# Constants moved into the first attention's block, finer first transfers, and that attention's steps in another order

## The edit

The first block is gone: its work is passed into the attention's block as functions. GpSimd makes the identities, the small constants and the head mask first, the window mask after the first batch's norm, and the rest after the second's. VectorE makes the masks, then takes the first statistics; its memsets come between the norm's steps. The tokens come in three transfers instead of two, the last one issued once the k and q weights have landed; the weights count on two semaphores. ScalarE loads its activation table ahead of its first use. In the units, the maxima are turned before the next scores (except in each third unit), projections move to other places, values come before the turned scores in even units, and VectorE's reciprocal and norm come before the shift. A small block behind the attention is folded into it.

```diff
-    PLAN = [[(1, "k")], [(1, "q")], [(-1, "o")], [(1, "v"), (2, "x")]]
+    START = [[], [], [], [(1, "v")]]
+    MID = [[], [(1, "k")], [(-1, "o")], []]
+    END = [[(1, "q")], [], [], [(2, "x")]]
...
-        if u + 1 < units:
-            turns += [("s", u + 1, r) for r in range(GROUPS)]
-        turns += [("m", u, 0)] + [("e", *e) for e in plan(u)] + [("p", u, r) for r in range(GROUPS)]
+        turns += [("e", *e) for e in of(START, u)]
+        first = [("s", u + 1, r) for r in range(GROUPS)] if u + 1 < units else []
+        turns += first + [("m", u, 0)] if u % UNITS == 2 else [("m", u, 0)] + first
+        turns += [("e", *e) for e in of(MID, u)] + [("p", u, r) for r in range(GROUPS)] + [("e", *e) for e in of(END, u)]
...
             @block.vector
             def _(eng):
-                for i in range(2):
-                    eng.memset(v_s[i][:, :, :, :], 0.0).then_inc(cleared, 1)
-                for i in range(UNITS):
-                    eng.memset(tops[i][:, :, :], 0.0).then_inc(cleared, 1)
+                eng.wait_ge(consts, prologue["heads_made"])
...
                 norm(0, 0)
+                for i in range(UNITS):
+                    eng.memset(tops[i][:, :, :], 0.0).then_inc(tops_cleared, 1)
                 norm(0, 1)
-                for s, v in x_landed[1:]:
-                    eng.wait_ge(s, v)
+                for i in range(2):
+                    eng.memset(v_s[i][:, :, :, :], 0.0).then_inc(cleared, 1)
                 norm(1, 0)
...
                 norm(1, 1)
+                prologue["vector"](eng)
+                eng.wait_ge(tops_cleared, UNITS)
                 for r in range(GROUPS):
                     maximum(0, r)
...
-                    shift(u)
-                    for r in range(GROUPS):
-                        if u + 1 < units:
-                            maximum(u + 1, r)
-                        if whole and r == 1:
-                            out(*whole)
-                    for e in plan(u):
-                        take(*e)
                     if b + 2 < B and u % UNITS == 1:
                         norm(b + 2, 0)
-                    if b + 2 < B and u % UNITS == 2:
+                    if b + 2 < B and u % UNITS == 3:
                         norm(b + 2, 1)
+                    shift(u)
+                    if whole:
+                        out(*whole)
+                    if u + 1 < units:
+                        for r in range(GROUPS):
+                            maximum(u + 1, r)
+                    for e in of(MID, u):
+                        take(*e)
...
             @block.scalar
             def _(eng):
-                eng.wait_ge(built, 10)
+                prologue["weights"](eng)
+                eng.preload_act_table(ACT.Exp)
...
-                for b in range(2):
-                    spread(b)
-                for s, v in w_landed:
-                    eng.wait_ge(s, v)
+                prologue["heads"](eng)
+                spread(0)
+                prologue["window"](eng)
+                spread(1)
+                prologue["others"](eng)
+                eng.wait_ge(*rest_landed)
...
                 for u in range(units):
+                    k = u % UNITS
+                    for e in of(START, u):
+                        make(*e)
+                    if k != 2:
+                        turn_tops(u)
                     if u + 1 < units:
                         scores(u + 1)
-                    turn_tops(u)
-                    for e in plan(u):
+                    if k == 2:
+                        turn_tops(u)
+                    for e in of(MID, u):
                         make(*e)
+                    if k % 2 == 0 and u:
+                        values(u - 1)
                     turned_scores(u)
-                    if u:
+                    if k % 2 == 1:
                         values(u - 1)
+                    for e in of(END, u):
+                        make(*e)
...
+        def vector_constants(eng):
+            for m in (wq3, wk3, wv3):
+                eng.memset(m[:, :, :], 0.0).then_inc(cleared, 1)
+            eng.memset(zero[:, :, :], 0.0).then_inc(cleared, 1)
+            eng.memset(half_ones[:, :, :], 0.0).then_inc(halves, 1)
...
+        def first_weights(eng):
+            for dst, w in ((wk0, "wk0"), (wq0, "wq0")):
+                eng.dma_start(dst[:, :, :], tiled(a[w])).then_inc(w0_landed, 16)
+            for dst, w in ((wv0, "wv0"), (wo0, "wo0")):
+                eng.dma_start(dst[:, :, :], tiled(a[w])).then_inc(w0_rest, 16)
+            eng.dma_start(bo0[:, :], a["bo0"].unsqueeze(0).to_broadcast([P, D])).then_inc(w0_rest, 16)
+
+        def first_tokens(eng):
+            for s, t0, t1 in ((x_first, 0, QT_N), (x_second, QT_N, 2 * QT_N), (x_rest, 2 * QT_N, TILES)):
+                if s is x_rest:
+                    eng.wait_ge(w0_landed, 32)
+                eng.dma_start(X[:, t0:t1, :], x_v[:, t0:t1, :]).then_inc(s, 16)
...
-        with nc.Block() as block:
-            @block.scalar
-            def _(eng):
-
-                eng.wait_ge(w1_landed, W1)
-                eng.activation(bq1s[:, :], bq1[:, :], ACT.Copy, scale=16 ** -0.5).then_inc(bias_scaled, 1)
-                eng.wait_ge(bias_scaled, 1)
+        def scale_bias(eng):
+            eng.wait_ge(w1_landed, W1)
+            eng.activation(bq1s[:, :], bq1[:, :], ACT.Copy, scale=16 ** -0.5).then_inc(bias_scaled, 1)
+            eng.wait_ge(bias_scaled, 1)
```

More of the change, by code:

```diff
@@ L688, in attention_crossed, with attention_banded @@
         nc.all_engine_barrier()
-def attention_banded(nc, name, env, q_scale, wq, wk, wv, wo, bo, x_landed, w_landed, other_loads):
+def attention_banded(nc, name, env, q_scale, wq, wk, wv, wo, bo, x_landed, qk_landed, rest_landed, prologue, other_loads, epilogue):
     X, ident, neg_half, eps = env["X"], env["ident"], env["neg_half"], env["eps"]
+    consts = prologue["consts"]
     DH, GROUPS, UNITS = 16, 4, 4
@@ L703, in attention_banded, with of @@
     BANKS = 7
-    PLAN = [[(1, "k")], [(1, "q")], [(-1, "o")], [(1, "v"), (2, "x")]]
+    START = [[], [], [], [(1, "v")]]
+    MID = [[], [(1, "k")], [(-1, "o")], []]
+    END = [[(1, "q")], [], [], [(2, "x")]]
     FIRST, REST = ["x", "k", "q"], [(0, "v"), (1, "x")]
     units = B * UNITS
-    def plan(u):
-        return [(u // UNITS + n, e) for n, e in PLAN[u % UNITS] if 0 <= u // UNITS + n < B]
+    def of(table, u):
+        return [(u // UNITS + n, e) for n, e in table[u % UNITS] if 0 <= u // UNITS + n < B]
     def part(u):
@@ L752, in attention_banded @@
         rsum, o_t = sb("rsum", [P, S]), sb("o_t", [P, 2, S])
-        built, cleared = sem("built"), sem("cleared")
+        built, cleared, tops_cleared = sem("built"), sem("cleared"), sem("tops_cleared")
         stats_done, var_done, veps_done, rstd_done, xn_done = (sem(n) for n in ("stats", "var", "veps", "rstd", "xn"))
@@ L797, in _ @@
             def _(eng):
+                prologue["tokens"](eng)
                 other_loads(eng)
@@ L819, in norm @@
                     if half == 0:
+                        if b < len(x_landed):
+                            eng.wait_ge(*x_landed[b])
                         for q, t in enumerate(tiles):
@@ L869, in out @@
                     eng.tensor_tensor(o_t[:, c, :], ps_o[:, 0:S], rsum[:, :], ALU.mult).then_inc(o_out, 1)
-                for s, v in x_landed[:1]:
-                    eng.wait_ge(s, v)
                 norm(0, 0)
+                for i in range(UNITS):
+                    eng.memset(tops[i][:, :, :], 0.0).then_inc(tops_cleared, 1)
                 norm(0, 1)
-                for s, v in x_landed[1:]:
-                    eng.wait_ge(s, v)
+                for i in range(2):
+                    eng.memset(v_s[i][:, :, :, :], 0.0).then_inc(cleared, 1)
                 norm(1, 0)
                 eng.wait_ge(built, 10)
-                eng.wait_ge(cleared, 2 + UNITS)
                 for e in FIRST:
@@ L917, in take @@
                     elif e == "q":
+                        eng.wait_ge(built, 10)
                         for v in range(2):
@@ L938, in _ @@
                 for u in range(units):
-                    for e in plan(u):
+                    for e in of(START, u) + of(MID, u):
                         take(*e)
@@ L942, in _ @@
                         exponential(u, r)
+                    for e in of(END, u):
+                        take(*e)
+                epilogue(eng)
             @block.gpsimd
@@ L1001, in make @@
                     else:
+                        eng.wait_ge(*(rest_landed if e == "v" else qk_landed))
                         wait_out(eng, b, "x")
@@ L1064, in _ @@
                     make(0, e)
+                eng.wait_ge(consts, prologue["window_made"])
                 scores(0)
@@ L1871, in decoder @@
         consts, cleared, halves, ctx_landed = sem("consts"), sem("cleared"), sem("halves"), sem("ctx_landed")
-        x_first, x_rest = sem("x_first"), sem("x_rest")
```

(89 more changed lines are left out.)

## What the kernel has to compute

```python
x = x + _L0_attn_ref(_layernorm(x), ...)       # banded attention: this is where the change acts
x = x + _L0_xattn_ref(_layernorm(x), ctx, ...)
x = x + _L0_ffn_ref(_layernorm(x), ...)        # 8 experts, top 2
x = x + _L1_attn_ref(_layernorm(x), ...)
x = x + _L1_xattn_ref(ctx, ctx, _layernorm(x), ...)
x = x + _L1_ffn_ref(_layernorm(x), ...)        # 8 experts, top 2
...
def _L0_attn_ref(x, W_qkv, W_proj, b_proj):    # x: 8 x 256 x 256, 16 heads of 16, float32
    qkv = (x @ W_qkv)...
    attn = einsum('bhqd,bhkd->bhqk', q, k) * scale
    attn = where(abs(i - j) <= 64, attn, -inf)
    out = einsum('bhqk,bhkd->bhqd', softmax(attn), v)
    return out @ W_proj + b_proj
```

## Baseline

| what | us |
|---|---|
| median of 3 runs (lowest, highest) | 1619.08 (1619.07, 1624.09) |
| the profiled execution's own time | 1630.61 |
| its span | 1628.9 |
| from the first scores (25.08) to the last values of the first attention (234.50) | 209.42 |
| TensorE busy in that stretch | 188.99 |
| VectorE busy in that stretch | 127.90 |
| first 256 KB of tokens, issue to landing | 3.6 |
| the other 1792 KB of tokens | 13.0 |
| the four first weights (q, k, v, o), issue to landing | 3.9, 7.1, 8.0, 8.5 |

### One profiled run, no edit

The page is one execution under the profiler, slowest core; times in us unless marked ns, Lnnn a source line. Parts: engine busy times, 40 slices in busy tenths (PEclk is TensorE's granted clock), DMA queues, the critical chain, the costliest instruction groups (busy, mean ns, idle before and its releaser), DMA issues. The chain is left out here.

```text
span 1628.9 us, 34750 instructions
## 1 busy us (share of the span) xinstructions
PE 1460.9 (90%) x11818; PEld 1175.9 (72%) x11819; DVE 737.9 (45%) x2088; ACT 618.7 (38%) x1716; POOL 488.3 (30%) x755
## 2 busy tenths in 40 slices
PE   4999978996599999969999999998799948999997
PEld 3666645664599999956777777776566638999997
DVE  4566645886233333324444444444278742222222
ACT  2333326652122222214455444544266413333342
POOL 2444441344222222222322323223124431222222
PEclk9999999997799999989999999999799858999999
DMA  9900002011133342330000000000301111443331
GB/s 313 330 19 2 2 7 109 31 54 59 34 87 86 85 132 43 84 73 1 1 1 1 1 0 2 1 1 0 110 14 41 54 53 34 134 98 88 92 86 30
DMA packets 79929, 97.60 MB, mean 60 GB/s; under 512 B 10539, under 2 KB 72851, under 8 KB 79827
## 3 DMA queue, kind: packets, MB, share of 16 engines
q1 hardware_dynamic: 64915, 77.85, 15.0%
q0 software_dynamic: 13680, 17.19, 6.1%
q10 hardware_dynamic: 1232, 1.18, 0.2%
HBM read 57.78 MB, written 39.59 MB: 60 GB/s over the span
## 5 line engine op out<-in xcount | busy, mean ns | idle before, releaser
L1329 POOL TENSOR_TENSOR L1a_prob<-L1a_prob,L1a_rtot 128x1024 f32<-128x1024 f32 x64 | 121.1, 1893 | 284.5 <-DVE L1a_rtot L1209 284.5
L1686 PEld LDWEIGHTS L0f_ps_h<-L0f_rows_t,L0f_w_up 128*128 128x128 f32 x1584 | 184.3, 194 | 11.7 <-issue 10.3
L1686 PE MATMUL L0f_ps_h<-L0f_rows_t,L0f_w_up 128*128 128x128 f32 x1584 | 185.9, 278 | 7.1 <-issue 7.1
L1747 ACT ACTIVATE L1f_hid<-L1f_ps_h,L1f_b_up 128x128 f32<-128x128 f32 x296 | 92.4, 363 | 166.3 <-PE L1f_ps_h L1686 166.3
L1686 PEld LDWEIGHTS L1f_ps_h<-L1f_rows_t,L1f_w_up 128*128 128x128 f32 x1184 | 139.4, 194 | 3.6 <-issue 1.8
L1686 PE MATMUL L1f_ps_h<-L1f_rows_t,L1f_w_up 128*128 128x128 f32 x1184 | 139.8, 277 | 1.4 <-ACT L1f_rows_t L1723 1.4
L1695 PE MATMUL L1f_ps_y<-L1f_w_down,L1f_hid 128*128 128x256 f32 x592 | 134.0, 379 | 0.3 <-ACT L1f_hid L1747 0.3
L1274 ACT ACTIVATE L1a_prob<-L1a_ps_s,L1a_nmax 128x256 f32<-128x256 f32 x256 | 118.2, 473 | 40.5 <-DVE L1a_nmax L1204 40.5
L1695 PEld LDWEIGHTS L1f_ps_y<-L1f_w_down,L1f_hid 128*128 128x128 f32 x592 | 109.6, 190 | 13.8 <-ACT L1f_hid L1747 0.5
L960 POOL TENSOR_SCALAR_AFFINE_SELECT L0a_prob<-L0a_prob 128x128 f32<-128x128 f32 (+1 forms) x256 | 78.8, 350 | 122.2 <-ACT L0a_prob L931 122.2
L1735 ACT ACTIVATE L0f_mid<-L0f_ps_h 128x256 f32<-128x256 f32 x72 | 27.6, 384 | 190.5 <-PE L0f_ps_h L1686 172.5
(11 more groups left out here) (337 smaller groups left out, 2778.8 us busy)
## 6 DMA issues: line engine op xcount, KB each, us to landing
expert_table<-zero SPq DMA_DIRECT2D x1, 16640.0 KB, 67.8
L0f_w_up<-in_w_dram SPq DMA_DIRECT2D x8, 1408.0 KB, 6.2
L1f_w_up<-in_w_dram SPq DMA_DIRECT2D x8, 1024.0 KB, 4.9
L1f_w_down<-in_w_dram SPq DMA_DIRECT2D x8, 1024.0 KB, 7.6
L0f_w_down<-in_w_dram SPq DMA_DIRECT2D x8, 768.0 KB, 8.2
L1f_rows<-expert_table SPq DMA_DIRECT2D x39, 130.0 KB, 2.3
L0f_rows<-expert_table SPq DMA_DIRECT2D x38, 130.0 KB
sums<-X SPq DMA_DIRECT2D x8, 256.0 KB, 2.1
```

Source lines behind the costliest of these rows:

```text
L1329: eng.tensor_tensor(v, v, r.unsqueeze(2).to_broadcast([P, 2 * QT_N, S]), ALU.mult).then_inc(norm_done, 1)
L1686: ins = eng.matmul(ps_h[:, c, o:o + P], w_up[par][:, t, w0:w0 + P], rows_t[:, t, :], start=(t == 0), stop=(t == DT - 1))
L1747: ins = eng.activation(hid[:, c, k * P:(k + 1) * P], ps_h[:, c, k * P:(k + 1) * P], ACT.Gelu, bias=b_up[par][:, 2 * c + k:2 * c + k + 1])
```

## Forecast, written ahead of the run

Bound by one chain through constants, first tokens, norm and projections before the first scores, then by TensorE in order; 9 + 14 + 0.5 = 23.5 us off 1619.1 gives about 1596 us, range 1589 to 1605.

## On the chip

The kernel now needs 1.4% less time.

| | before | after |
|---|---|---|
| time, median (lowest to highest) | 1619.07 us (1613.85 to 1624.09, 4 runs) | 1596.08 us (1595.48 to 1597.25, 4 runs) |
| ratio, 95% interval | | 0.9856 (0.9837 to 0.9876) |
| first scores begin | 25.08 us | 17.46 us |
| first scores to the end of the last values | 210.24 us | 197.04 us |
| from there to the next attention's first statistics | 6.83 us | 6.37 us |

Up to the first statistics of the second attention the two traces differ by 7.62 + 13.20 + 0.46 = 21.28 us. The profiled execution of before was one of its long ones (1630.61 us against a median of 1619.07), so the whole spans, 1628.9 and 1594.5 us, are not compared; the stretch of the first attention is.

The account below looks back on a forecast made before the run.

Parts of the forecast that it names:

- the terms of the sum: The forecast's three gains: 9 us at the start, 14 in the loop and 0.5 at the end, together 23.5 us.
- The start: Before the first scores: first statistics near 4.4 us, 7.9 sooner, and the table load's 1.28 saved; 9 us counted.
- VectorE's late constants: About 2.3 us of VectorE work ahead of the first maxima, which may give back some of the start's 9.2 us.
- The loop: In the units, turned scores wait 16.8 us for the next unit's maxima; the new order brings 14 us back.
- two helpers: Turning the maxima before the next scores moves most banks one place back; values matmuls fill the gap in even units.
- the ring: The order of PSUM banks; turned scores wait 16.8 us because their bank is freed by the next unit's maxima.
- The second helper: In even units, values matmuls now fill the gap before the turned scores; counted within the loop's 14 us.
- The end: Behind the last values: one block and its barrier go, about 0.5 us.
- The way to slower: In odd units the shift, behind reciprocal and norm, comes too late: 2.8 us in each of 16, 45 us; chance 0.03.

## Looking back

### Why the prediction was right

**The outcome.** 1596 us was forecast and 1596.1 measured, 23.0 us less than before. Two causes add: the constants and the table load taken off the path to the first scores (first scores 7.6 us sooner; the new start and end with the old order ran 7.9 us faster), and the new order of the units (13.2 us in the stretch from first scores to last values; the new order with the old start ran 14.2 us faster). The larger one rests on a single move, turning the maxima ahead of the next scores: done alone on the new start, it shortened the stretch from 210.0 to 199.3 us. That forecast and median agree within 0.1 us is luck, since the runs of before spread over 10 us and the terms of the sum were off by 1.4 and 0.8 us; that they agree within a few us is not, since the runs bear out each term in the main.

**The start, forecast 9 us, 7.6 in the two traces.** The statistics were to begin near 4.4 us and began at 4.26. The table load was to leave the path and did: the copy that had waited for it began 2.47 us after the first transposes before, and 1.13 us after. The Trainium skill, in ScalarE: Activation LUTs, section What ACT_TABLE_LOAD costs, gives about 1283 ns for the load, and both traces show 1.28 us; the drain of another 1380 ns that it adds for a switch of tables does not show in the 1.34 us gained here, where the load was the launch's first.

What missed is the speed of the first projections. In these traces TensorE's first work runs at half speed: the first k matmuls took up to 767 ns each, later ones 379, which by the durations is the lower of the clock's two levels, 1.2 against 2.4 GHz, though the granted clock of that stretch reads 1.00. In the traces before and after, only 1.09 us of transposes come ahead of them. When they get faster varies by run: the eight q matmuls took 1.89 us in the trace before, 2.87 after, and between 1.89 and 3.20 in six further kernels, one of them with the old start at 2.83. Compared at like speed the start gained 25.08 - 16.45 = 8.6 us (1.89 in both) or 26.36 - 17.46 = 8.9 us (2.83 and 2.87), so the 9 of the sum was the right size and the pair of traces was an unlike one. The Trainium skill, in TensorE: Matmul & The Clock Gate, section What's actually happening, says that the array starts at 1.2 GHz and that the number of slow matmuls at the start changes from run to run of one kernel; these traces agree.

VectorE's late constants, which were feared to hold up the first maxima, cost nothing: the maxima began 1.32 us after the first scores, against 1.24 before.

**The loop, forecast 14 of the 16.8 us of waits, 13.2 measured.** The wait of the turned scores for the next unit's maxima fell from 16.8 to 2.3 us, 14.5 less, and part of that went to small new waits (2.3 us for GpSimd's masks on the probabilities, against 0.8). The prediction named two helpers: turning first, which moves the banks one place back in the ring, and values that fill the gap in even units. Turning first is the one that counts, and it has a second effect that the prediction did not name: the shift no longer stands, waiting, ahead of the maxima, which begin 0.37 us after the mask matmuls instead of 1.42. No run separates this from the place in the ring. The second helper was given too much: the whole rest of the new order, the moved values in it, gains nothing in the middle of the loop (four units took 24.69 us with the turning moved alone and 24.77 with everything). It gains 2.25 us (199.29 to 197.04) at the ends, where projections are missing. There the moved values do count: with only the projections put back the wait of 1.54 us for maxima in the third unit stays away, with only the values put back it is there again.

What the prediction did not see is how the other moves lean on each other. With the whole new order but the maxima turned late, the stretch was 218.9 us (1.6 of them a piece at a granted clock of 0.53), longer than the 210.2 of the old kernel: the last unit of each four, which no longer had a projection between turning and turned scores, waited 1.87 us for the maxima. With only the projections put back it was 205.5 us: the scores then waited 10.2 us for exponentials to free their banks. With only the values put back it was 203.7 us.

**The end, forecast 0.5 us, measured 0.46.** One block less between the last values and the next attention. The prediction took the 0.5 from no row; the gap itself bears it out at the same clock, 6.83 and 6.84 us in two traces with the old end, 6.37 in two with the new one. The clock can hide it: in four further traces with the new end the granted clock fell to between 0.50 and 0.54 there, the last output projection took 3.5 to 3.75 us instead of 1.97, and the gap 7.9 to 8.1 us.

**The way to slower** was a shift that comes too late in odd units, behind the reciprocal and a norm. It did not happen: in an odd unit of the changed kernel the reciprocal began at 110.04 us, before the unit's own turning at 112.59, and the shift followed that turning by 0.42 us, while the scores still ran. Nowhere in the changed kernel's stretch do the turned scores wait for the shift.

**What stays open.** The traces account for 21.3 of the 23.0 us up to the second attention; with the start taken at like speed they account for 22.3 to 22.6. The rest is less than the spread of the runs of before (1613.85 to 1624.09 us), and no run separates it. VectorE's new order (reciprocal and norm ahead of the shift) was not tried alone; with VectorE's old order and the turning moved, the middle of the loop was as fast. But it was in place in all three kernels with one piece put back, so its share in what these lost is not known. The parts of the start were not tried one by one either. What the finer token transfers gave is not shown. An estimate from the rows: in the old transfers the second batch's tokens had landed at 14.3 us (13.0 after the issue at 1.34), and VectorE takes that batch's statistics (1.0 us, at 9.52 in the new kernel) ahead of the k product (1.53 us, at 13.34). With the old transfers the k product would have ended near 16.9 us, still ahead of ScalarE's q product, which ended at 17.37, so the first scores would hardly have come later.

### What to carry to other kernels

When an in-order engine waits for a short reduction, look at what the reducing engine did just before: if it stood at an instruction that waits for the first engine's next step, move that step ahead of the work whose result is to be reduced. Here one such move in the order was worth 10.75 us of 13, and the others mostly filled holes that they themselves had made. A reordering is measured one piece alone as well as one piece put back: by what each piece cost when put back, 6.7, 8.5 and 21.9 us (about 20 of them at the same clock), one would have counted the 13.2 us gain more than two and a half times.

### What the runs showed of the hardware

The first q projection of the launch, the same eight matmuls in all eight traces, took between 1.89 and 3.20 us, a difference of 1.3 us, with a granted clock of 1.00 in the windows of both a quick and a slow one. Two traces of a start should be compared on the durations of its first matmuls before their difference is read as an effect of a change.

Later in the stretch the granted clock does show what happened. Where it fell to 0.50, the lower level, the output projection behind the last values took 3.75 us; where it stayed at 1.00 it took 1.97. Two traces of a stretch should be compared on their granted clock too.
